# Batch 1's sum of tokens and attention made once and centred by a product; the last tokens' states summed on POOL

## The diff under test

Batch 1's sum of tokens and attention was formed twice by products, once centred and once not. It is now formed once, copied by ACT, and centred by a product of the copy, as batch 0's was. The last tokens' operations leave DVE for POOL (`last_tokens`), where they stand among the reads of expert numbers and the expert copies, which are split by batch. ACT does all eight expert copies; logarithm and exponential of the decay are separate calls; some warm-up products go; batch 1's expert layers write another bank.

```diff
-        ends = sb("ends", [128, B, 244])
+        ends = sb("ends", [128, B, 272])
...
+        def layer_of(b, c):
+
+            return half(ps[0][0], c)
+
         def zc_of(b):
 
             return half(ps[0][0], 1) if b == 0 else half(ps[1][1], 0)
 
         def ends_of(b):
+
 
             e = ends[:, b, :]
             return (e[:, 0:142], e[:, 0:8], e[:, 8:16], e[:, 16:78], e[:, 80:142],
-                    e[:, 144:152], e[:, 152:160], e[:, 160:168], e[:, 168:176], e[:, 176:238], e[:, 240:241])
+                    e[:, 144:152], e[:, 152:160], e[:, 160:168], e[:, 244:252], e[:, 176:238], e[:, 176:177])
...
                 sp.dma_start(xlast[CH * h:CH * h + CH, 1, :], x[1, :, T - 1, :]).then_inc(ld["s_xl1"], 16)
             load_experts(3)
             picked.update(routes(sp_groups[8:32]))
-            sp.wait_ge(s_exv, 1)
-            sp.wait_ge(s_exa, 7)
+            sp.wait_ge(s_exa, 8)
             for g in sp_groups:
                 sp.dma_start(wsel[:, g:g + 1, :, :], wexp[:, bass.ds(picked[g], 1), :, :]).then_inc(s_sel[g // 32][g // 16 % 2], 16)
...
+            def ends_step(ins, b):
+
+                ins.then_inc(s_end, 1)
+                counts[0] += 1
+                pool.wait_ge(s_end, counts[0])
+
+            def last_tokens(b):
+
+                T, B1, C1, Bn, Cn, e8, r8, du8, w8, BC, bcs = ends_of(b)
+                e = ends[:, b, :]
+                pool.wait_ge(s_dl, 2 * b + 1)
+                ends_step(pool.tensor_tensor(du8, slot(b, K0)[:, LR:L], bc(bdt[:, 0:1], [128, TL]), ALU.add), b)
+                pool.wait_ge(s_xc, b + 1)
+                pool.wait_ge(s_u, 2 * b + 1)
+                ends_step(pool.tensor_tensor(du8, du8, u[b][:, LR:L], ALU.mult), b)
+                pool.wait_ge(s_Tc, b + 1)
+                ends_step(pool.tensor_tensor(w8, B1, du8, ALU.mult), b)
+                pool.wait_ge(s_e8, b + 1)
+                ends_step(pool.tensor_tensor(w8, w8, e8, ALU.mult), b)
+                ends_step(pool.tensor_tensor(BC, Bn, Cn, ALU.mult), b)
+                ends_step(pool.tensor_tensor(e[:, 256:264], e[:, 244:252], e[:, 243:251], ALU.add), b)
+                ends_step(pool.tensor_tensor(e[:, 244:252], e[:, 256:264], e[:, 254:262], ALU.add), b)
+                ends_step(pool.tensor_tensor(e[:, 256:264], e[:, 244:252], e[:, 240:248], ALU.add), b)
+                pool.wait_ge(s_r8, b + 1)
+                ends_step(pool.tensor_tensor(w8, e[:, 256:264], r8, ALU.mult), b)
+                ends_step(pool.tensor_tensor(w8, w8, C1, ALU.mult), b)
+                for n in (32, 16, 8, 4, 2, 1):
+                    ends_step(pool.tensor_tensor(e[:, 176:176 + n], e[:, 176:176 + n], e[:, 176 + n:176 + 2 * n], ALU.add), b)
+                ends_step(pool.tensor_tensor(bcs, bcs, du8[:, TL - 1:TL], ALU.mult), b)
+                pool.tensor_tensor(w8[:, TL - 1:TL], w8[:, TL - 1:TL], bcs, ALU.add).then_inc(s_lE8, 1)
+                pool.wait_ge(s_lE8, b + 1)
+
+            counts = [0]
...
             shared_experts()
             for k in range(8):
                 experts(k)
-            picked.update(routes(pool_groups[16:32]))
-            pool.wait_ge(s_exv, 1)
-            pool.wait_ge(s_exa, 7)
-            for g in pool_groups:
-                pool.dma_start(wsel[:, g:g + 1, :, :], wexp[:, bass.ds(picked[g], 1), :, :]).then_inc(s_selp[g // 32][g // 16 % 2], 16)
+            def chosen(groups):
+                for g in groups:
+                    pool.dma_start(wsel[:, g:g + 1, :, :], wexp[:, bass.ds(picked[g], 1), :, :]
+                                   ).then_inc(s_selp[g // 32][g // 16 % 2], 16)
+
+            picked.update(routes([g for g in pool_groups[16:] if g < GB]))
+            last_tokens(0)
+            pool.wait_ge(s_exa, 8)
+            chosen([g for g in pool_groups if g < GB])
+            picked.update(routes([g for g in pool_groups if g >= GB]))
+            last_tokens(1)
+            chosen([g for g in pool_groups if g >= GB])
...
 
-            def rdecay(b, c):
+            def log_decay(b, c):
 
                 act.wait_ge(s_E, back(b, c))
                 act.activation(half(rden[b], c), half(slot(b, K1), c), ACT.Ln, bias=ceps[:, 1:2]).then_inc(s_lE, 1)
+
+            def rdecay(b, c):
+
                 act.wait_ge(s_lE, back(b, c))
...
             def relu(b, c, l):
                 act.wait_ge(s_l1 if l == 0 else s_l2, at(b, c))
-                act.activation(half(slot(b, K1), c), half(ps[b][0], c), ACT.Relu).then_inc(s_r1 if l == 0 else s_r2, 1)
+                act.activation(half(slot(b, K1), c), layer_of(b, c), ACT.Relu).then_inc(s_r1 if l == 0 else s_r2, 1)
 
...
             experts(2)
             tokens_next(1)
             experts(3)
+            log_decay(0, 1)
             tokens(1, 1)
             end_decay(0)
             ends_copied(0)
             square(whole, 3)
+            rdecay(0, 1)
             experts(4)
             rstd(whole, 3)
-            rdecay(0, 1)
+            experts(5)
+            log_decay(0, 0)
+            rdecay(0, 0)
             experts(6)
             experts(7)
-            rdecay(0, 0)
             general(0)
             swish(1)
             softplus(1, 1)
@@ -594,11 +644,13 @@
             square2(0)
             decay(1, 0)
             rstd2(0)
+            log_decay(1, 1)
             rdecay(1, 1)
             end_decay(1)
             ends_copied(1)
             relu_in(0, 0)
             relu_in(0, 1)
+            log_decay(1, 0)
             rdecay(1, 0)
             relu(0, 0, 0)
             relu(0, 1, 0)
@@ -607,9 +659,9 @@
             ffn_copy(0, 1, 0)
             relu(0, 0, 1)
             relu(0, 1, 1)
+            z_copied(1)
             square2(1)
             rstd2(1)
-            z_copied(1)
             relu_in(1, 0)
...
                 if b == 1:
-                    pe.wait_ge(s_exa, 6)
+                    pe.wait_ge(s_exa, 7)
                 for c in range(2):
...
-            def with_states(b, to, w):
-
+            def with_states(b, to):
+
+                pe.wait_ge(ld["s_attv"], 48)
                 for c in range(2):
                     pe.wait_ge(s_yg, at(b, c))
-                    last = mm(to[64 * c:64 * c + 64, :], wout[:, w, :], half(slot(b, K1), c), start=False, stop=True,
+                    last = mm(to[64 * c:64 * c + 64, :], wout[:, :], half(slot(b, K1), c), start=False, stop=True,
                               skip_group_check=True)
                 return last
 
@@ -786,20 +839,12 @@
                 with_tokens(b, z_of(b), c_ii)
 
             def z_closed(b):
-                with_states(b, z_of(b), 0).then_inc(s_zr, 1)
-
-            def centered2():
-
-                pe.wait_ge(s_zc, 1)
-                mm(zc_of(0), c_kc, half(cr[0], 0), start=True, stop=True).then_inc(s_z2, 1)
-
-            def zc_opened():
-
-                pe.wait_ge(s_yt, 2)
-                with_tokens(1, zc_of(1), c_cc)
-
-            def zc_closed():
-                with_states(1, zc_of(1), 1).then_inc(s_z2, 1)
+                with_states(b, z_of(b)).then_inc(s_zr, 1)
+
+            def centered2(b):
+
+                pe.wait_ge(s_zc, b + 1)
+                mm(zc_of(b), c_kc, half(cr[b], 0), start=True, stop=True).then_inc(s_z2, 1)
 
...
-                if l == 0 and b == 1 and c == 1:
-                    pe.wait_ge(s_zc, 2)
+                if l == 0 and b == 1:
+                    pe.wait_ge(s_r2, c + 1)
                 per, g0 = 128 // GT, (2 * b + c) * GB // 2
                 for i in range(4):
-                    mm(half(ps[b][0], c)[:, 128 * i:128 * i + 128], onehott[:, g0 + per * i:g0 + per * i + per, :], bparts[:, l, :],
+                    mm(layer_of(b, c)[:, 128 * i:128 * i + 128], onehott[:, g0 + per * i:g0 + per * i + per, :], bparts[:, l, :],
                        start=i == 0, stop=False, skip_group_check=True)
...
                 to = half(ps[1][0], c)
+                pe.wait_ge(s_fz if c == 0 else s_zc, c + 1)
                 pe.wait_ge(s_t2c, at(1, c))
...
-                    last = mm(half(ps[0][0], 0)[64 * c:64 * c + 64, :], woT[:, :], half(slot(0, K3), c), start=True, stop=True)
+                    last = mm(half(ps[1][0], 0)[64 * c:64 * c + 64, :], woT[:, :], half(slot(0, K3), c), start=True, stop=True)
...
                 elif k == 7:
-                    pe.wait_ge(s_exv, 1)
+                    pe.wait_ge(s_exa, 6)
...
             token_weights()
-            keep_warm(16, ps[1][0][:, 0:HL])
+            keep_warm(10, ps[1][0][:, 0:HL])
             tokens(0, 0, range(4))
-            keep_warm(6, ps[1][0][:, 0:HL])
             tokens(0, 1, range(4))
             tokens_last(0)
...
             z_closed(0)
             z_opened(1)
-            centered2()
+            centered2(0)
             variance2(0)
...
             ffn_layer(0, 0, 1)
             ffn_layer(0, 1, 1)
-            zc_opened()
-            zc_closed()
+            z_closed(1)
             ffn_turn(0, 0, 1)
+            centered2(1)
```

(51 more changed lines are left out.)

## The computation

```python
def tower(x, ...):
    h = tok_ref(x, tok_W)                     # patches, real FFT, one product
    h = h + attn_ref(layernorm(h), ...)       # selective scan, below
    h = h + ffn_ref(layernorm(h), ...)        # two layers, one of 16 experts per 32 tokens
    return h

def attn_ref(x, ...):
    x_int, res = split(x @ W_in)
    xc = swish(conv(x_int))                   # causal, 4 taps
    dl, Bm, Cm = split(xc @ W_x)              # 16, 64, 64
    delta = softplus(dl @ W_dt + b_dt)
    dA = delta[..., None] * A                 # A = -exp(A_log), 64 states
    e = exp(reverse_cumsum(shift_left(dA)))
    s = cumsum(delta * u * Bm * e) / (e + 1e-12)
    y = sum_over_states(s * Cm) + u * D
    return (y * swish(res)) @ W_out

def ffn_ref(x, ...):
    h = relu(x @ Wi.T + bi)
    for l in range(2):
        h = relu(h @ Ws[l].T + bs[l] + h @ Wr[l, e].T + br[l, e] + h)   # e by group of tokens
    return h @ Wo.T + bo
```

## Where the time went without the edit

| | |
|---|---|
| median, lowest, highest of 3 | 99.44, 99.13, 103.36 us |
| profiled execution: own time, span | 99.06 us, 97.3 us |
| PE busy | 86.8 us (89%), x613 |
| DVE busy | 55.9 us (57%), x117 |
| ACT busy | 55.3 us (57%), x94 |
| POOL busy | 43.6 us (45%), x67 |
| chain that ended last | PE 38%, ACT 24%, DMA 13%, DVE 7%, issue 6%, POOL's queue 6% |
| costliest group | POOL, 32 copies of expert weights, 17.3 us |

### Profiler output for the unedited kernel

How to read it: one execution, slowest core, us unless ns; L and a number is a source line. 1 busy time by engine, 2 the same in 40 slices (tenths; PEclk the granted TensorE clock), 3 DMA queues, 4 the chain that set the end, 5 groups by cost and what they waited for, 6 DMA issues and landing times.

```text
span 97.3 us, 1982 instructions
## 1 busy us (share of the span) xinstructions
PE 86.8 (89%) x613; PEld 46.1 (47%) x613; DVE 55.9 (57%) x117; ACT 55.3 (57%) x94; POOL 43.6 (45%) x67
## 2 busy tenths in 40 slices
PE   5999999974999999996999999679889997999980
PEld 1375534441435455452564333134578332479670
DVE  2007003036406899999768877999898525145260
ACT  0133004056639997974798999869885345533400
POOL 3000089999049999392000899998950000000000
PEclk9999999999999999999999999999999999999999
DMA  1999999999999999500001699999998656302304
GB/s 28 187 205 201 203 186 188 218 261 177 204 297 242 164 200 150 121 0 0 0 3 61 215 307 319 315 319 309 319 321 279 209 185 204 115 0 45 68 5 108
DMA packets 24265, 16.87 MB, mean 173 GB/s; under 512 B 5963, under 2 KB 23054, under 8 KB 24254
## 3 DMA queue, kind: packets, MB, share of 16 engines
q1 hardware_dynamic: 19894, 11.02, 53.8%
q0 software_dynamic: 2080, 4.88, 16.9%
q10 hardware_dynamic: 2280, 0.84, 5.2%
HBM read 7.82 MB, written 0.52 MB: 86 GB/s over the span
## 4 chain that ended last, share of the span: by engine, by line
PE 38%; ACT 24%; DMA 13%; DVE 7%; issue 6%; POOLq 6%; POOL 3%; ACTq 1%; DVEq 0%
DMA cst<-shape_constants 9%; PE ps L707 8%; PE ps L850 6%; POOLq L319 6%; DMA rid<-in_L_ffn_route_id 4%; PE ps L738 4%; ACT xs L473 3%; ACT L467 3%; ACT xs L474 3%; ACT u L463 3%; ACT xs L475 3%; PE ps L815 2%; PE ps L821 2%; DVE xs L1137 2%; PE ps L868 2%
## 5 line engine op out<-in xcount | busy, mean ns | idle before, releaser
L378 POOL DMA_DIRECT2D wsel<-wexp x32 | 17.3, 539 | 10.1 <-issue 9.8
L355 POOL TENSOR_TENSOR wrn<-wrn,wsh 128x512 f32<-128x512 f32 x8 | 13.4, 1680 | 3.2 <-DMA wrn<-in_L_ffn_Wr 2.7
L648 PE MATMUL ps<-xs,weff 128*128 128x512 f32 x32 | 14.4, 592 | 0.0
L913 PE MATMUL ps<-warm 128*128 128x512 bf16 x36 | 10.7, 454 | 1.2 <-DVE warm L1016 1.2
L648 PEld LDWEIGHTS ps<-xs,weff 128*128 128x128 f32 x32 | 5.9, 190 | 6.0 <-issue 5.5
L850 PE MATMUL ps<-wsel,xs 128*32 128x128 f32 x256 | 8.0, 274 | 0.5 <-ACT xs L537 0.3
L541 ACT ACTIVATE xs<-ps 128x512 f32<-128x512 f32 x8 | 4.7, 595 | 5.3 <-PE ps L850 5.3
L850 PEld LDWEIGHTS ps<-wsel,xs 128*32 128x32 f32 x256 | 6.7, 110 | 1.9 <-ACT xs L537 1.3
L707 PE MATMUL ps<-xn,w_conv 64*128 64x512 f32 x32 | 7.4, 601 | 0.0
L438 ACT ACTIVATE tok<-ps 64x512 f32<-64x512 f32 x3 | 3.1, 1045 | 7.4 <-PE ps L648 7.4
L1250 DVE COPY xs<-ps 128x512 f32<-128x512 f32 x6 | 4.1, 690 | 5.2 <-PE ps L859 5.1
(11 more groups left out here) (159 smaller groups left out, 170.8 us busy)
## 6 DMA issues: line engine op xcount, KB each, us to landing
wsel<-wexp SPq DMA_DIRECT2D x32, 128.0 KB, 3.2
wsel<-wexp POOLq DMA_DIRECT2D x32, 128.0 KB, 4.1
xs<-in_x SPq DMA_DIRECT2D x14, 256.0 KB, 8.8
wrn<-in_L_ffn_Wr SPq DMA_DIRECT2D x4, 512.0 KB, 8.1
xs<-in_x ACTq DMA_DIRECT2D x2, 256.0 KB, 6.1
out_tokens<-xs SPq DMA_DIRECT2D x4, 128.0 KB, 2.0
taps<-in_L_attn_conv_k POOLq DMA_DIRECT2D x1, 256.0 KB, 8.6
cst<-shape_constants POOLq DMA_DIRECT2D x1, 160.0 KB, 8.3
```

The costliest lines, as they stand in the source:

```text
L355: pool.tensor_tensor(wrn[:, l, e:e + 4, :], wrn[:, l, e:e + 4, :], bc(wsh[:, l:l + 1, :], [HID, 4, HID]), ALU.add).then_inc(s_pre, 1)
L378: pool.dma_start(wsel[:, g:g + 1, :, :], wexp[:, bass.ds(picked[g], 1), :, :]).then_inc(s_selp[g // 32][g // 16 % 2], 16)
L648: last = mm(half(ps[b][0], k), weff[:, q, :, :], xs[:, b, 8 * k:8 * k + 8, V * q:V * q + V], start=q == 0, stop=q == 3)
L913: mm(bank, warm[:, 0:128], warm[:, :], start=True, stop=True)
```

## Timing with the edit

The kernel now needs 8.0% more time.

The changed kernel took 108.89 us (median of four executions, 106.66 to 110.16) beside 99.28 us before (98.49 to 103.36); the ratio is 1.080, 95% interval 1.070 to 1.090. The profiled execution took 106.66 us with a span of 104.8 us, 7.5 us longer than the 97.3 us of before.

The account below looks back on a forecast made before the run. It took batch 1's serial run from the last tokens' sums to the expert layers as the bound, with POOL's queue deciding: 99.44 + 1.8 + 1.8 - 0.6 = 102.4 us, leaned 0.6 lower to 101.8, range 99.3 to 103.9.

Parts of the forecast that it names:

- POOL now decides: +1.8 us: Before batch 1's gating: POOL's in-order queue has the last tokens' correction ready at about 75.9 us, adding 1.8 us.
- the price of a read of an expert number: In POOL's queue: each expert number read into a register costs 0.55 us, from (52.7 - 44.5)/15.
- The price that had looked weakest: In POOL's queue: a small operation with its semaphore takes an estimated 0.27 us, bounded by 0.66; called the weakest term.
- The lean of 0.6 us toward the cheap side: On the summed time: forecast set 0.6 us below 102.4, since small POOL operations' price likely errs to the cheap side.
- Copy and product stand in the run, +1.8 us: Behind batch 1's sum: the centring's copy and product, 0.58 + 1.12 us plus two hand-overs, lengthen the serial run by 1.8 us.
- The bias products move, -0.6 us: At batch 1's norm: the bias products move ahead of the norm's consumer, saving 0.6 us.
- Batch 1 may come forward by 0.6 us, I count nothing: Earlier centring, removed warm-up products and one DVE copy fewer may save 0.6 us; uncounted, as POOL's queue starts no sooner.
- Strongest way to be not slower: Small POOL operations of 0.2 us or less: POOL done near 73, DVE gates 1.2 us earlier, 99.5 us; within 2% 0.33.

## Afterwards

### Why the prediction was wrong in size and right in its direction

It named 101.8 us (99.3 to 103.9) and slower by over 2% as the likeliest; the ratio 1.080 puts the changed kernel near 107.2 us. The direction was right, and so was the path, POOL's queue in front of the gating; the time lies outside the range, because the term for POOL was 1.8 us where 5.2 were measured and a term for TensorE's clock was missing. It also gave the wait for POOL no more weight than the longer centring (1.8 us each), where the wait was the main cause.

**The main cause** is that the last tokens' sums, which the gating of batch 1 on DVE waits for, moved to POOL, behind 22 expert copies and ten reads of expert numbers. Moved alone, they made the kernel before 6.6% slower (106.17 us, ratio 1.048 to 1.085); with them put back on DVE in the changed kernel, 1.1% was left (100.84 us, ratio 0.989 to 1.033).

**"POOL now decides: +1.8 us": right mechanism, mis-sized.** The prediction had batch 1's correction ready at 75.9 us; POOL finished at 78.95 and DVE's gating addition ran at 79.33 against 74.13, +5.2 us. The step that failed is the price of a read of an expert number: 0.55 us, taken from a stretch from 44.5 to 52.7 us in which hardly anything was transferred. Behind POOL's own 22 copies, with the DMA engines 0.90 busy from 65 to 70 us, ten reads took 7.9 us instead of 5.5: 2.4 of the missing 3.4 us. The first three loads took 0.83 to 1.04 us, while POOL's copies were still landing, and the last five 0.29 to 0.39 us. The copies ended 0.4 us late, the sums took 5.1 us instead of 4.9, and 0.4 us of hand-over from POOL to DVE wasn't counted. The price that had looked weakest held: a small POOL operation began every 0.28 us, 0.20 of it the operation, where 0.27 was estimated. The lean of 0.6 us toward the cheap side was for a doubt about the wrong term.

**A missing term: the clock, +1.0 us.** While it waited for the gating, TensorE did 0.91 us of work between 75 and 80 us, and the granted clock was 0.82 there and 0.50 from 80 to 85, the lower of its two levels (1.2 GHz). The attention product took 2.48 us where 1.26 had stood, and from gating to the product with `wi`, which opens the expert stage, 10.62 us passed; with products of zeros in the idle time it was 1.21 and 9.61. With the sums moved alone and the centring as before, this stretch took 9.00 us instead of 7.81, 1.2 us more at the same low clock. The Trainium skill ("TensorE: Matmul & The Clock Gate", Part 1: The HAM clock gate) says that the throttled state is the default and activity releases it; by that rule TensorE's wait also slows the products behind it, and this case's trace agrees: 0.50 granted behind a wait of 5.66 us. Filling the gap didn't make the kernel faster as a whole: 108.28 us, and in the profiled execution the clock was lower further on.

**"Copy and product stand in the run, +1.8 us": right.** The centring's copy and product lengthen the run from the sum to the norm. With the last tokens' sums on DVE and the clock full, gating to `wi` took 9.62 us against 7.81, +1.8. Behind POOL, going back to direct centring returned 1.0 us of it (9.61 instead of 10.62), as a DVE copy of 0.69 us then stood ahead of the norm's multiplication; its attention product still took 2.48 us at the low clock.

**"The bias products move, -0.6 us": right.** From the product with `wi` to the expert layer 2.07 us against 2.62. **"Batch 1 may come forward by 0.6 us, I count nothing": right to count nothing.** With the sums on DVE the gating came 0.7 us earlier; in the changed kernel, POOL's end hid any such gain.

**"Strongest way to be not slower", 0.2 us or less per small operation:** it didn't happen, since one began every 0.28 us. By an estimate from these rows POOL would even then have been done near 76 us: 36 operations, both batches', save 0.08 us each of the 78.95. DVE was ready at 73.53.

From the profiled execution before, 99.06 us, the terms as measured add up: +5.2 for the gating, +1.8 for the centring, +1.0 for the clock, -0.55 for the bias products, 106.5 us; the profiled execution after took 106.66.

### What to carry to other kernels

Before work is handed to a less busy engine, lay out that engine's whole instruction list up to the consumer, with its register reads and DMA issues, which no busy share shows: POOL was 45% busy before the change, 49% behind it, and still the latest. Price each item from a stretch with the traffic that it will meet. A small dependent chain that gates the end belongs ahead of what can wait (put ahead of the ten reads alone, it had the gating 4.1 us sooner here) or on the engine that consumes it, and a new wait on TensorE like this one of 5.66 us should be given a price for the clock as well.

### What the runs showed of the hardware

- A read of one number into a register on POOL took 0.55 us from 44.5 to 53 us with the DMA engines nearly idle up to 50 us, 0.62 us with the SP queue's copies alone running, 0.79 us right behind 22 copies of POOL's own; the first load there took 1.04 us, and 0.63 us was a read's price when the same ten began 9 us behind those copies. In all runs the loads of 0.6 us and more began while packets of POOL's own copies still moved (in the changed kernel up to 70 us). Whether it is POOL's queue or the fuller DMA engines (full from 65.4 to 67.8 us, 0.56 to 0.79 busy from 70 to 73.2) wasn't told apart.
- Single small operations on POOL took much longer than 0.20 us: 0.65, 1.05 and 0.68 us between 65.8 and 71.0 us with the sums right behind the 22 copies, but also 1.03 us at 48.45 with direct centring, where nothing was transferred. What does it is open.
- On 128x8 a POOL multiplication took 0.20 us, DVE's 0.13 to 0.16. The Trainium skill ("GPSIMD Engine Reference", 3.1 Elementwise) gives 1.96 times DVE's time for an addition of 2048 columns; no run here shows that width, and at 8 columns the ratio was 1.25 to 1.5.
- TensorE's clock also fell early in some profiled executions, and not where the change acts: in the one with direct centring to 0.78 from 5 to 10 us and to 0.68 from 25 to 30 us. The changed kernel has 12 warm-up products fewer in its first part, and whether they matter there wasn't tried; the kernel before, which has them, also had executions with a mean granted clock of 0.96 to 0.98.
